# Two attention layers in one launch: layer 1 scores from two fp32r parts in 64-row halves instead of three bf16 parts in 96 rows

## What was changed

q and k are split into two fp32r parts (high and rest), one ACT copy and one DVE subtraction for each tile in place of two of each. A head now has 50 rows: 16 high, 16 high or rest, 2 for the maximum (rows 32 and 33), 16 rest or high. Two heads share the 128 partitions, one from row 0 and one from row 64, so the score and chunk matmuls contract over 50 rows that start at row 0 or 64; their order is set so that neighbours mostly lie on different halves. The chunks of cross attention are 402 wide instead of 401. Split tiles go to buffers of their own (eight for the context keys, partly in the area of the exponentials), and one store is made for each tile instead of one for four; DRAM copies are F32. The rows that held the constant ones came from DRAM; now POOL fills them, and POOL also clears the maximum's rows of a q stack before the chunks of each group (`m_clear`).

```diff
+HROW = 64
-MROW = 96
-NSTK = MROW + 2 * G
+MROW = 32
+NSTK = 50
+PR = G // 2
-MC1 = -(-NK // 4)
+MC1 = 402
-        ks = [place(f"ks{p}", [P, G, NKP], BF16, R2 + 13312 * p) for p in range(2)]
+        ks = [place(f"ks{p}", [P, PR, NKP], F32R, R2 + 13312 * p) for p in range(2)]
-        qs = [place(f"qs{p}", [P, G, NQ], BF16, R4 + 4096 * p) for p in range(2)]
+        qs = [place(f"qs{p}", [P, PR, NQ], F32R, R4 + 4096 * p) for p in range(2)]
...
                 def stack_q(g, unit, q):
-                    for r in range(6):
-                        sp.dma_start(qs[unit % 2][span(16 * r, 16), :, :],
-                                     scr[q][QSPLIT[r]].rearrange("(g h d) n -> g d h n", h=G, d=DH1)[g]) \
+                    for z in range(2):
+                        src = heads_of(halves_of[q], g, z)
+                        for row, piece in ((0, 0), (DH1, 0), (MROW + 2, 1)):
+                            sp.dma_start(qs[unit % 2][span(HROW * z + row, DH1), :, :].bitcast(F32), src[piece]) \
...
                 for i in range(2):
-                    sp.wait_ge(s["s3_done"], b * 14 + 4 * i + 8)
-                    sp.dma_start(scr["kx"][:, P * i:P * i + P, :].rearrange("s p n -> p s n"), stk[:, :, :]) \
-                      .then_inc(s["sp_stored"], 16)
+                    for n in range(4 * i, 4 * i + 4):
+                        store_halves(stk[n][:, :, 0:CHK[n % 4][1]], "kx", i, *CHK[n % 4], n + 5)
                     stack_k(i, i, "k", own)
                     stack_q(i, i, "q")
...
+                    if unit >= 2:
+                        then_batch(pool.drain())
+                        pool.memset(qs[p][span(MROW, 2), :, :].bitcast(F32), 0.0)
+                        then_batch(pool.memset(qs[p][span(HROW + MROW, 2), :, :].bitcast(F32), 0.0))
+                        pool.sem_inc(s["m_clear"], 1)
...
                 def max_chunk1(unit, n):
-                    cross, p, i, q, c = unit >= NG, unit % 2, n // QT % G, n % QT, n // (G * QT)
+                    cross, p, c = unit >= NG, unit % 2, n // (G * QT)
+                    j, q, z = n // (2 * QT) % PR, n // 2 % QT, n % 2
+                    rows = span(HROW * z, NSTK)
                     if n == 0:
+                        pe.wait_ge(s["m_clear"], b * (2 * NG) + unit + 1)
...
-                    pe.matmul(bank(4 + n % 4, kn), qs[p][0:MROW, i, span(P * q, P)], ks[p][0:MROW, i, span(k0, kn)],
+                    pe.matmul(bank(4 + n % 4, kn), qs[p][rows, j, span(P * q, P)], ks[p][rows, j, span(k0, kn)],
...
-                            pe.matmul(bank(score_bank(unit, n)), ks[p][0:NSTK, i, span(P * k, P)], qs[p][0:NSTK, i, :],
+                            j, rows = (i ^ 1) // 2, span(HROW * ((i ^ 1) % 2), NSTK)
+                            pe.matmul(bank(score_bank(unit, n)), ks[p][rows, j, span(P * k, P)], qs[p][rows, j, :],
...
-                def thirds(tiles, dst, width):
-                    for n in range(tiles[0], tiles[-1] + 2):
-                        if n in tiles:
-                            sc.wait_ge(s["pj_done"], b * 14 + n + 1)
-                            sc.activation(dst(n, 0), ps[:, n % 4, 0:width(n)], ACT.Copy).then_inc(s["s1_done"], 1)
-                        if n - 1 in tiles:
-                            sc.wait_ge(s["r_done"], b * 14 + n)
-                            sc.activation(dst(n - 1, 1), pt[:, (n - 1) % 4, 0:width(n - 1)], ACT.Copy) \
-                              .then_inc(s["s2_done"], 1)
+                def highs(tiles, dst, width):
+                    for n in tiles:
+                        sc.wait_ge(s["pj_done"], b * 14 + n + 1)
+                        sc.activation(dst(n, 0), ps[:, n % 4, 0:width(n)], ACT.Copy).then_inc(s["hi_done"], 1)
...
-                sc.wait_ge(s["sp_stored"], b * 128 + 64 + 16)
-                thirds(range(4, 8), key_tile, key_width)
-                sc.wait_ge(s["sp_stored"], b * 128 + 80 + 16)
-                thirds(range(8, 12), key_tile, key_width)
+                highs(range(4, 7), key_tile, key_width)
+                sc.wait_ge(s["sp_stored"], b * SP_BATCH + 64 + 16)
+                highs(range(7, 12), key_tile, key_width)
...
                 max_rows1(0)
+                sc.wait_ge(s["sp_stored"], b * SP_BATCH + 192 + 16)
                 for g in range(NG):
                     exps1(g)
...
-                def rests(tiles, dst, width):
...
+                def lows(tiles, dst, width):
+                    for n in tiles:
+                        dve.wait_ge(s["hi_done"], b * 14 + n + 1)
+                        dve.tensor_tensor(dst(n, 1), ps[:, n % 4, 0:width(n)], dst(n, 0).bitcast(F32), ALU.subtract) \
+                           .then_inc(s["lo_done"], 1)
```

More of the change, by code:

```diff
@@ L44 @@
 MC0 = 402
-MC1 = -(-NK // 4)
-CH1 = [((MC1 - 1) * c, MC1) for c in range(4)]
+MC1 = 402
+CH1 = [(min(400 * c, NK - MC1), MC1) for c in range(4)]
 CHK = [(0, 402), (402, 400), (802, 400), (1202, 400)]
-MROW = 96
-NSTK = MROW + 2 * G
-QSPLIT, KSPLIT = (0, 0, 1, 1, 0, 2), (0, 1, 0, 1, 2, 0)
+HROW = 64
+MROW = 32
+NSTK = 50
+PR = G // 2
 MASKED = -1e30
@@ L59 @@
 E_BATCH1 = NG * G * (QT + KT)
-POOL_BATCH = 5
+SP_BATCH = 16 * (4 + 8 + 2)
+POOL_BATCH = 5 + 6 + 12
 DVE_HEAD, DVE_BATCH = 4, 93
@@ L141, in program @@
         m3 = place("m3", [P, QT, 3], BF16)
-        m2 = place("m2", [P, QT, G, 2], BF16)
+        m2 = place("m2", [P, QT, PR, HROW + MROW + 2], BF16)
         acc, rec = (place(n, [P, NQ], F32, xn_at + o) for n, o in (("acc", 0), ("rec", 2048)))
@@ L166, in program @@
                                        for i, n in enumerate(("qa_hi", "qa_lo", "qb2", "qbm", "qmm")))
-        qs = [place(f"qs{p}", [P, G, NQ], BF16, R4 + 4096 * p) for p in range(2)]
+        qs = [place(f"qs{p}", [P, PR, NQ], F32R, R4 + 4096 * p) for p in range(2)]
         vx = place("vx", [P, KT, D], F32, R4 + 8192)
-        stg = [place(f"stg{i}", [P, 3, NQ], BF16, cn_at + 3072 * i if i < 3 else R4 + 8192 + 13312) for i in range(4)]
-        stk = place("stk", [P, 3, 1602], BF16, cn_at)
+        stg = [place(f"stg{i}", [P, 2, NQ], F32R, pt_at + 4096 * i) for i in range(4)]
+        stk = [place(f"stk{n}", [P, 2, CHK[0][1]], F32R, cn_at + 3232 * n if n < 3 else pt_at + 3232 * (n - 3))
+               for n in range(8)]
         act = place("act", [P, FF // P, NQ], F32, R4)
@@ L181, in program @@
         ps = ctx.enter_context(nc.psum_tensor("ps", [P, 8, 512], F32))
+        halves_of = {n: nc.dram_tensor(f"halves_{n}", (2, D, m), F32, kind="Internal").ap()
+                     for n, m in (("q", NQ), ("k", NQ), ("qx", NQ), ("kx", NK + 1))}
         names = """settled su_evac su_mm consts_loaded w_loaded a_stored0 a_stored1 su_loaded0 su_loaded1
@@ L187, in program @@
             w_full w_free m_ready qk_done exp_done pv_done u_done b_added
-            keys_ready heads_loaded p_split sum_mm rec_done b_moved ut_done o0_done dve_head dve_step
-            xn_ready xnt_mm xnt_ready pj_done s1_done s2_done r_done s3_done sp_stored stack_loaded0 stack_loaded1 stack_more0 stack_more1
+            keys_ready m_clear p_split sum_mm rec_done b_moved ut_done o0_done dve_head dve_step
+            xn_ready xnt_mm xnt_ready pj_done hi_done lo_done sp_stored stack_loaded0 stack_loaded1 stack_more0 stack_more1
             v_mm v_evac w1_full w1_free m1_ready qk1_done exp1_done m1_rows pv1_done vg_ready o1_free ao_done
@@ L213, in key_tile @@
         def key_tile(n, r):
-            return stk[:, r, span(*CHK[n % 4])]
+            return stk[n - 4][:, r, 0:CHK[n % 4][1]]
         def key_width(n):
@@ L314, in _, with heads_of @@
                 sp.wait_ge(s["o0_done"], b + 1)
-                for p in range(2):
-                    sp.dma_start(ks[p][MROW:NSTK, :, :], t["head_rows"].bitcast(BF16)).then_inc(s["heads_loaded"], 16)
+                def heads_of(src, g, z):
+                    return src.rearrange("s (g j z d) n -> g z s d j n", j=PR, z=2, d=DH1)[g, z]
                 def stack_q(g, unit, q):
-                    for r in range(6):
-                        sp.dma_start(qs[unit % 2][span(16 * r, 16), :, :],
-                                     scr[q][QSPLIT[r]].rearrange("(g h d) n -> g d h n", h=G, d=DH1)[g]) \
-                          .then_inc(s[f"stack_loaded{unit % 2}"], 16)
+                    for z in range(2):
+                        src = heads_of(halves_of[q], g, z)
+                        for row, piece in ((0, 0), (DH1, 0), (MROW + 2, 1)):
+                            sp.dma_start(qs[unit % 2][span(HROW * z + row, DH1), :, :].bitcast(F32), src[piece]) \
+                              .then_inc(s[f"stack_loaded{unit % 2}"], 16)
                 def stack_k(g, unit, k, pieces):
@@ L329, in stack_k @@
                     for k0, kn in pieces:
[L330 to L335, removed]
+                        for z in range(2):
+                            src = heads_of(halves_of[k], g, z)[:, :, :, span(k0, kn)]
+                            for row, piece in ((0, 0), (DH1, 1), (MROW + 2, 0)):
```

(81 more changed lines are left out.)

## What the kernel has to compute

```python
# layer 0
score = einsum('bhqd,bhkd->bhqk', Q, K) / sqrt(256)
x = layernorm(softmax(score) @ V @ Wo + x) * gamma + beta
# layer 1; linear() uses weights rounded to 8-bit levels
def cross_attn(x, ctx, qw, kw, vw, ow, ob):          # H, DH = 16, 16
    q, k, v = (linear(...) reshaped to (B, N, H, DH))
    sim = einsum('bihd,bjhd->bhij', q, k) * DH ** -0.5
    return linear(softmax(sim) @ v, ow, ob)
x = cross_attn(ln1(x), ln1(x), q1, k1, v1, o1, o1_b) + x      # self
x = cross_attn(ln2(x), context, q2, k2, v2, o2, o2_b) + x     # cross
x = geglu_ff(ln3(x)) + x
```

## Baseline

| | us |
|---|---|
| measured, median of 3 | 3324.36 (3320.08 to 3324.65) |
| span of the profiled execution | 3329.0 |
| PE busy | 2899.2 (87%) |
| PE weight loads busy | 1697.3 (51%) |
| DVE busy | 2271.4 (68%) |
| ACT busy | 1238.3 (37%) |
| POOL busy | 358.8 (11%) |
| chain that ended last | PE 69%, DVE 12%, issue 7%, DMA queue of SyncE 4%, ACT 3%, DMA 3% |

### Profiler output for the unedited kernel

One profiled execution on the slowest core, in us unless ns is written; L12 is line 12 of the kernel. 1 busy time (PEld: TensorE's weight loads), 2 busy tenths in 40 slices (PEclk: granted clock), 3 DMA queues, 4 the chain that ended last, 5 costly groups with the idle time before them and its releaser, 6 DMA issues.

```text
span 3329.0 us, 41759 instructions
## 1 busy us (share of the span) xinstructions
PE 2899.2 (87%) x12388; PEld 1697.3 (51%) x12388; DVE 2271.4 (68%) x3919; ACT 1238.3 (37%) x2228; POOL 358.8 (11%) x252
## 2 busy tenths in 40 slices
PE   4899997789799998778889999769989999977897
PEld 3677762222477775222257777322236777722224
DVE  3798856776378875668638885668835888566762
ACT  0233324267133342426513332334642333242671
POOL 3894000200000000020000000002000000002000
PEclk7899997789899998769989999787889999977898
DMA  7000003311000002213010000231201000023210
GB/s 235 13 4 5 0 7 84 64 35 21 30 7 6 3 1 69 47 38 55 1 33 7 6 0 3 75 65 25 42 1 33 7 6 0 18 72 64 35 21 26
DMA packets 89636, 105.26 MB, mean 32 GB/s; under 512 B 13862, under 2 KB 78187, under 8 KB 89136
## 3 DMA queue, kind: packets, MB, share of 16 engines
q1 hardware_dynamic: 88944, 102.52, 13.2%
q0 software_dynamic: 512, 0.53, 0.1%
HBM read 79.00 MB, written 23.47 MB: 31 GB/s over the span
## 4 chain that ended last, share of the span: by engine, by line
PE 69%; DVE 12%; issue 7%; SPq 4%; ACT 3%; DMA 3%; POOL 0%; ACTq 0%; DVEq 0%; POOLq 0%
PE ps L754 7%; PE ps L724 6%; PE ps L773 6%; PE ps L816 4%; PE ps L611 3%; PE ps L582 3%; PE ps L583 3%; PE ps L614 3%; PE ps L612 3%; PE ps L615 3%; PE ps L613 3%; PE ps L568 3%; PE ps L599 3%; PE ps L603 3%; PE ps L602 3%
## 5 line engine op out<-in xcount | busy, mean ns | idle before, releaser
L896 ACT ACTIVATE pt<-ps 128x512 f32<-128x512 f32 x1088 | 587.8, 640 | 311.2 <-PE ps L754 310.2
L1133 DVE TENSOR_REDUCE nmp<-ps 128x1 f32<-128x401 f32 x1024 | 508.6, 566 | 141.9 <-PE ps L724 141.3
L724 PE MATMUL ps<-ks,qs 96*128 96x401 bf16 (+1 forms) x1280 | 462.4, 419 | 125.9 <-DMA qs<-scr_q 68.2
L840 ACT ACTIVATE pt<-ps 128x512 f32<-128x512 f32 x416 | 248.6, 598 | 847.7 <-PE ps L603 781.1
L754 PE MATMUL ps<-qs,ks 104*128 104x512 bf16 x1088 | 411.5, 415 | 51.4 <-DVE qs L1142 21.8
L1017 DVE TENSOR_TENSOR acc<-acc,pt 128x512 f32<-128x512 f32 x384 | 276.1, 719 | 210.2 <-ACT ph L841 200.9
L754 PEld LDWEIGHTS ps<-qs,ks 104*128 104x128 bf16 x1088 | 102.6, 101 | 458.9 <-ACT pt L896 325.4
L773 PE MATMUL ps<-pt,vg 128*32 128x512 f32 x2176 | 313.8, 642 | 11.6 <-ACT pt L896 11.6
L1019 DVE TENSOR_TENSOR pl<-pt,ph 128x512 fp32r<-128x512 f32 x416 | 301.3, 724 | 0.0
L724 PEld LDWEIGHTS ps<-ks,qs 96*128 96x128 bf16 x1280 | 132.9, 105 | 324.2 <-DVE nmp L1133 94.4
L990 DVE TENSOR_REDUCE nmp<-ps 128x1 f32<-128x402 f32 x512 | 269.5, 566 | 7.5 <-PE ps L583 4.5
(11 more groups left out here) (209 smaller groups left out, 4243.5 us busy)
## 6 DMA issues: line engine op xcount, KB each, us to landing
scr_kx<-stk SPq DMA_DIRECT2D x8, 1201.5 KB, 5.1
ks<-scr_kx SPq DMA_DIRECT2D x96, 100.1 KB, 3.5
ks<-scr_kx SPq DMA_DIRECT2D x96, 100.0 KB, 5.1
abuf<-scr_a SPq DMA_DIRECT2D x34, 256.0 KB, 2.6
ks<-scr_k SPq DMA_DIRECT2D x96, 64.0 KB, 3.0
qs<-scr_q SPq DMA_DIRECT2D x96, 64.0 KB, 2.8
qs<-scr_qx SPq DMA_DIRECT2D x96, 64.0 KB, 2.8
cn<-in_ctx SPq DMA_DIRECT2D x5, 1152.0 KB
```

The lines of the kernel that those rows point to most:

```text
L724: pe.matmul(bank(4 + n % 4, kn), qs[p][0:MROW, i, span(P * q, P)], ks[p][0:MROW, i, span(k0, kn)], start=True, stop=True).then_inc(s["w1_f ...
L896: sc.activation(pt[:, n % 8, :], ps[:, score_bank(unit, n), :], ACT.Exp, scale=DH1 ** -0.5) \
L1133: dve.tensor_reduce(dst, ps[:, 4 + n % 4, 0:m], AX.X, ALU.max, negate=True) \
```

## On the chip

The edit cost 5.2% of the run time.

| | before | after |
|---|---|---|
| measured, median | 3324.51 us (3320.08 to 3331.28) | 3499.58 us (3481.14 to 3512.05) |
| ratio | | 1.0519, 95% interval 1.0496 to 1.0542 |
| span of the profiled execution | 3329.0 us | 3487.0 us |
| mean granted clock over the span | 0.893 | 0.823 |

The change made the kernel slower by 175 us.

What follows compares the result with a forecast made beforehand. The prediction took PE, in order behind round trips, to set the cross groups' pace. It summed 43 us from the groups and 28 from the split stage to 71, took 60, and forecast 3264 us, range 3205 to 3345.

Steps and rivals of the forecast that it cites:

- the clock of the groups: Cross groups: granted clock read as 0.88 before the change; the sum has no term for a change in it.
- 43 us from matmuls side by side: Cross groups with a following one: row halves stream together, about 0.3 us a k tile over 12 tiles, 3 groups, 4 batches.
- 28 from the split stage: Splitting q and k: second ACT and DVE passes and a 3.71 us store wait go, 7 us a batch saved.
- strongest other way: Groups: PE less occupied, granted clock falls, k tile grows some 0.7 us, about 3396 us; slower had chance 0.25.
- The gain from the halves: Cross-group k tiles: neighbours on different row halves work together in about two of three, about 0.3 us a tile.
- The row in which the prediction saw no engine full: First cross group: DVE busy 34.57 of 47 us, ACT 30.43; PE in order, behind round trips, sets the pace.
- POOL's fills of the constant rows: Split stage and stacks: new POOL fills, like the larger stores, should hide; no cost counted.
- the stages that were counted as nothing: Chunk stage alone waits for DVE (31.43 of 32 us busy) and gains nothing; last group, without chunks, also counted nothing.
- The 360 us that the prediction gave layer 1: Layer 1, where the change acts, taken as about 360 us of each of the four batches.

## Afterwards

### Why the prediction was wrong

The forecast was 3264 us, faster by 60; the kernel took 3499.58 us where 3324.51 stood, slower by 175.

**The main cause is TensorE's clock.** A group works through k tiles, each of four scores, the chunk matmuls between them and the matmuls with the values. After the change a score or chunk matmul contracts only 50 rows, in fp32r, and in the groups TensorE stays at 1.2 GHz far longer: over the second cross group the granted clock was 0.72 in place of 0.89, and a k tile takes 4.97 us at 1.2 GHz where it takes 3.36 at 2.4. The three cross groups with a following one cost 169.4 us a batch in place of 139.3, the self groups 70.7 in place of 62.1: 39 of the 41.9 us that a batch of layer 1 lost. About 2 us of that is the tile at full clock, 3.36 us in place of 3.30. That the rows count is shown by the smallest edit: the changed kernel with 64 rows contracted in place of 50, the 14 added ones being ones against zeros, took 3389.56 us, 110 us less, at 0.80 in that group in place of 0.72. With 114 rows in one contraction it was 0.94 and 3363.43 us. With 50 rows always on the same half of the array it was 0.52 and 3808.91 us, in bf16 3685.19 us and again 0.52.

**The step that failed** is the clock of the groups. The sum, 43 us from matmuls side by side and 28 from the split stage, carried it over from the kernel before, where it read 0.88 in a cross group, and so put it at nothing; it cost some 36 us a batch, 146 in all (the loss of the groups less that of the tile at full clock, an estimate from the numbers above).

The prediction named the fallen clock as its strongest other way, gave slower a chance of 0.25 and priced it at 3396 us. That direction was right, its price and its reason were not. It took a k tile at 1.2 GHz to be 0.7 us longer than before; it is 1.6 us longer than at 2.4. Since only part of the tiles ran there, the three cross groups lost 120 us in all, near the 100 it counted; but the self groups, which it did not price, lost another 34, and the split stage lost 14 where it counted on 28 gained. The reason was that matmuls side by side would leave TensorE less occupied in time; but with all score and chunk matmuls on one half TensorE was busy 40.00 of 40.00 us in the last cross group, and the clock stayed at 0.50. The page "TensorE: Matmul & The Clock Gate" of the Trainium skill, section "The HAM clock gate", says that the throttled state is the default and that activity releases it. Being busy in time did not release it in those 40 us, and the measurement decides.

**What stays open** is the part of the number format, and how the rows act on the clock. The same 50-row halves in bf16 took 3298.95 us, with the clock at 0.91 in the group; 114 rows in fp32r had 0.94: neither the rows nor the format alone does what both do in the change. In the bf16 run the weight loads are shorter (about 97 ns on the mean in place of 237 and 273) and the transfers of the parts half as large; which of these, or whether the format itself, lifts the clock was not separated. With one half only, the last group ran at 1.00 in bf16 and at 0.50 in fp32r, with TensorE busy throughout in both; that, too, is not explained.

**The gain from the halves was read too large.** The forecast was 0.3 us a k tile, 43 us in all, since neighbours on different halves would stream at once. They do: a score and a chunk start 0.09 us apart in place of 0.23. But a tile is a chain: from the first score to the last 1.64 us, through the exponential that frees a bank and ACT's pace; from the last score, over the last chunks, to the values 0.66; the values 1.00. Only the middle term is shortened by halves. In bf16 it fell to 0.49, so the tile took 3.13 us in place of 3.30: 0.17 us, or 24 us over 144 tiles. In fp32r even this is lost at full clock: the weight load took 0.18 us in place of 0.10 and a score 0.50 in place of 0.39, the first term grew to 1.75, the middle one was 0.61, and the tile took 3.36. That the format would lengthen a score inside a round trip was missing from the sum. The row in which the prediction saw no engine full has TensorE busy 44.34 of 47.00 us, in records that overlap.

**The fills did not hide.** The stage in which q and k are split and stored was to save 7 us a batch, and POOL's fills of the constant rows were to cost nothing. With the fills moved behind the layer norms, run once, it took 45.5 us in place of 51.2, so 5.7 us are there: the mechanism and nearly the size were right. But as the change stands the fills run while DVE does its first layer norm, four tensor_scalar instructions took 7.58 us in place of 1.38, and the stage took 54.7 us. The fills thus cost 9.2 us a batch, some 37 us in all. Each of the four instructions ended 0.15 us after one of four fills in turn, while the small tensor_tensor instructions just before took 0.16 us beside a fill, as they did in the kernel before. The page "SBUF — State Buffer" of the Trainium skill, in its section "Summary: rules for kernel authors", says that where DVE and GpSimd run together and DVE is in a mode that uses two ports, the one that issues second is blocked until the first has finished. The ends of the four instructions fit that; which mode DVE was in no run shows.

**Right were** the stages that were counted as nothing: the cross chunks alone, where DVE's maxima set the pace at 1.2 GHz on both sides, took 40.7 us in place of 39.6, and the last group 25.3 in place of 24.5. The 360 us that the prediction gave layer 1 end with the last cross group; with the feed-forward a batch of it is 439 us, which changes no term of the sum.

### What to carry to other kernels

Before matmuls are made smaller in rows to be packed side by side, look at the granted clock of the stage: where TensorE's clock goes up and down, rows left out of a contraction can cost more than the packing gives, as here, and contracting the tile's remaining rows as well, ones against zeros, is a cheap trial. Price a faster instruction by the term of the chain that it stands in, not by the engine's total: here a score with the longer weight load of fp32r lengthened the round trip it stands in. That POOL is idle does not make fills on it free: put them where no DVE instruction runs that they hold up.

### What was not expected of the hardware

- Matmuls that followed each other without a gap for 40 us, scores over 50 rows in fp32r and the values between them, left the clock at 1.2 GHz in the last cross group; with 114 rows in the same format it was 1.00 there.
- 14 rows of ones against zeros in each half, which change no score, moved the clock over the second cross group from 0.72 to 0.80 and the kernel by 110 us.
- DVE's tensor_scalar on 128x4 elements took 2.70 us beside a POOL fill of two partitions, 0.17 without.
